# Cross attention: exponentials kept in the scores' PSUM bank, and one VectorE operation that scales both heads

**Profiler page.** One profiled execution on the slowest core, in us unless ns is written; L12 is line 12 of the kernel. 1 busy time (PEld: TensorE's weight loads), 2 busy tenths in 40 slices (PEclk: granted clock), 3 DMA queues, 4 the chain that ended last, 5 costly groups with the idle time before them and its releaser, 6 DMA issues. The chain is left out here.

```text
span 493.7 us, 8036 instructions; the slowest of 8 cores (479.5 to 493.7 us)
## 1 busy us (share of the span) xinstructions
PE 417.2 (84%) x2741; PEld 321.6 (65%) x2741; DVE 321.0 (65%) x654; ACT 223.6 (45%) x609; POOL 209.2 (42%) x198
## 2 busy tenths in 40 slices
PE   0359876996588699899889999999999997778996
PEld 0257543552265376656577899899999987566985
DVE  3405889687379958686336777777777778753432
ACT  1214533343166337474335545655554554425432
POOL 2257859489399800200015456455545444211000
PEclk9957989698759889999999999999999999999999
DMA  7940460000064000000040005002100200000001
GB/s 171 174 112 1 112 177 0 1 0 1 0 220 158 36 1 1 1 2 1 1 191 2 1 1 193 2 1 92 64 2 1 113 0 1 2 0 2 1 0 44
DMA packets 14075, 23.29 MB, mean 47 GB/s; under 512 B 5673, under 2 KB 12526, under 8 KB 13268
## 3 DMA queue, kind: packets, MB, share of 16 engines
q1 hardware_dynamic: 12516, 21.46, 14.5%
q0 software_dynamic: 832, 1.06, 1.1%
q10 hardware_dynamic: 688, 0.26, 0.2%
HBM read 22.24 MB, written 0.52 MB: 46 GB/s over the span
## 5 line engine op out<-in xcount | busy, mean ns | idle before, releaser
L829 POOL TENSOR_TENSOR group_low<-staging,group_high 128x512 fp32r<-128x512 f32 (+1 forms) x18 | 33.2, 1861 | 37.4 <-ACT group_high L1097 37.4
L248 POOL TENSOR_TENSOR q_crossed<-q_crossed,sin_q 96x1024 f32<-96x1024 f32 x16 | 39.8, 2488 | 17.8 <-ACT q_crossed L200 17.8
L366 DVE TENSOR_TENSOR q_straight<-q_straight,q_crossed 96x512 f32<-96x512 f32 x32 | 38.7, 1248 | 9.3 <-POOL q_crossed L248 9.0
L514 PE MATMUL a_weight_ps<-ident,a_weights 128*86 128x128 f32 x192 | 29.6, 294 | 7.6 <-DVE a_weights_t L635 7.6
L570 ACT ACTIVATE a_weights<-a_score_ps,a_peak 128x257 f32<-128x257 f32 x64 | 29.6, 470 | 12.0 <-DVE a_peak L630 11.9
L647 DVE TENSOR_SCALAR a_weights<-a_weights,a_inverse 128x257 f32<-128x257 f32 x64 | 32.3, 547 | 1.1
L514 PEld LDWEIGHTS a_weight_ps<-ident,a_weights 128*86 128x86 f32 x192 | 20.8, 130 | 13.9 <-issue 12.2
L69 PE MATMUL s_vg_ps<-group_low,rows_high 128*128 128x512 f32 x64 | 28.0, 438 | 1.9 <-ACT s_values L1063 1.8
L200 ACT ACTIVATE q_crossed<-q_big_ps 96x1024 f32<-96x1024 f32 x16 | 16.3, 1022 | 28.8 <-PE q_big_ps L71 28.8
L1028 ACT ACTIVATE s_prob<-s_ok 128x256 f32<-128x256 f32 x16 | 6.7, 417 | 47.1 <-DVE s_ok L1158 47.1
L1199 DVE RECIPROCAL s_inv_z<-s_s_ps 128x256 f32<-128x256 f32 x16 | 28.0, 1747 | 0.0
(11 more groups left out here) (264 smaller groups left out, 1283.5 us busy)
## 6 DMA issues: line engine op xcount, KB each, us to landing
staging<-in_slot_w SPq DMA_DIRECT2D x4, 2304.0 KB, 10.9
staging<-in_wq SPq DMA_DIRECT2D x4, 512.0 KB, 13.2
fold_w<-in_xwo_t SPq DMA_DIRECT2D x1, 2048.0 KB, 14.5
staging<-in_ffn_a SPq DMA_DIRECT2D x1, 1856.0 KB, 9.5
staging<-in_wkq SPq DMA_DIRECT2D x4, 384.0 KB, 11.6
staging<-in_ffn_b SPq DMA_DIRECT2D x1, 1344.0 KB, 6.8
staging<-in_ctx POOLq DMA_DIRECT2D x2, 510.0 KB, 11.4
fold_w<-in_wqr_t SPq DMA_DIRECT2D x1, 768.0 KB, 12.8
```

The lines of the kernel that those rows point to most:

```text
L248: pool.tensor_tensor(crossed[h % 2][:, :, :, :], crossed[h % 2][:, :, :, :], over_batches(rotation["sin_q"][:, :, :]), ALU.mult).then_inc( ...
L366: last = dve.tensor_tensor(straight[h % 4][:, c, :, :], straight[h % 4][:, c, :, :], crossed[h % 2][:, 1 - c, :, :], ALU.add)
L514: last = pe.transpose(weight_ps[0:LN, e, c * P:(c + 1) * P], weights[u % NW][:, e, c * LN:(c + 1) * LN], ident[:, :])
L829: pool.tensor_tensor(low, part_of(staging[m % 2], part), high.bitcast(F32), ALU.subtract).then_inc(low_ready[part], 1)
```

**Timings so far.**

| | us |
|---|---|
| time, median of 3 runs (range) | 495.27 (494.31 to 497.08) |
| the profiled execution: its time | 495.61 |
| its span (slowest core, 3) | 493.7 |
| span of the other cores | 479.5 to 492.7 |
| PE, DVE, ACT busy over the span | 417.2, 321.0, 223.6 |
| 137 to 184 us: PE, DVE, ACT, POOL busy; granted clock | 38.82, 38.96, 24.34, 32.53; 0.80 |
| 184 to 236 us: PE, DVE, ACT, POOL busy; granted clock | 48.40, 39.34, 31.71, 4.25; 1.00 |

**Task.**

```python
q_r = einsum('bshq,hqr->bhsr', q_big, W_qr)         # 16 heads, 32 queries per batch entry
k_r = einsum('bld,hdr->bhlr', kv_r, W_kr)           # 257 keys
scores = einsum('bhsr,bhlr->bhsl', q_r, k_r)
attn = softmax(scores, axis=-1)
ctx_c = einsum('bhsl,bld->bhsd', attn, kv_r)
...
x = x + ctx @ Wo.T
```

**Change tried.** The exponentials are written over the scores, in PSUM. VectorE then reads both heads' exponentials from there, multiplies them with the inverse sums (broadcast along the keys) in one `tensor_tensor`, and writes the weights to SBUF; before, two `tensor_scalar` worked in place in SBUF. The scores of unit u now wait until unit u-2 has been scaled, and the wait for a free `weights` buffer moves from ScalarE to VectorE.

```diff
@@ TensorE
                     pe.wait_ge(s["keys_low_ready"], b + 1)
-                    until(pe, s["weighed"], u - 1)
+                    until(pe, s["scaled"], u - 1)
@@ ScalarE
-                    until(act, s["weights_turned"], u - NW + 1)
                     until(act, s["inverted"], u - NW + 1)
                     for e in range(2):
-                        last = act.activation(weights[u % NW][:, e, 0:L], score_ps[u % 2][:, e, 0:L], ACT.Exp, bias=peak[:, u % NW, e:e + 1],
+                        last = act.activation(score_ps[u % 2][:, e, 0:L], score_ps[u % 2][:, e, 0:L], ACT.Exp, bias=peak[:, u % NW, e:e + 1],
                                               accum_out=total[:, u % NW, e:e + 1])
@@ VectorE
                     dve.wait_ge(s["inverted"], u + 1)
-                    for e in range(2):
-                        last = dve.tensor_scalar(weights[u % NW][:, e, 0:L], weights[u % NW][:, e, 0:L], inverse[:, u % NW, e:e + 1], None, ALU.mult)
-                    last.then_inc(s["scaled"], 1)
+                    until(dve, s["weights_turned"], u - NW + 1)
+                    dve.tensor_tensor(weights[u % NW][:, :, 0:L], score_ps[u % 2][:, :, 0:L], inverse[:, u % NW, :].unsqueeze(2).to_broadcast([P, 2, L]),
+                                      ALU.mult).then_inc(s["scaled"], 1)
```

**Forecast.** The prediction took the loop through TensorE's scores and VectorE's scaling as the bound: 12 to 13 us more in the last 17 units, about nothing net earlier, up to 8 us possible from the clock; 508 us, from 500 to 516.

**After the run.** Run time went up by 8.3%.

The changed kernel takes 539.64 us (median; 535.25 to 540.37) against 494.88 us in the same comparison: ratio 1.0832, 95% interval 1.0762 to 1.0902. It is slower by about 45 us, where 13 us were forecast.

What follows compares the result with a forecast made beforehand.

Steps and rivals of the forecast that it cites:

- The wait closes a loop of scores, peak, copy, reciprocal and scaling: TensorE's scores of unit u must wait until VectorE has scaled unit u-2, late in its step, instead of for the exponentials.
- The loop takes 2.9 us at full clock: Unit without context matmuls: 1.45 us peak to scaling, 0.69 scaling, 0.63 scores, about 0.1 handovers; pair 4.73 to about 6.3.
- The new operation takes 0.69 us where the pair took 0.62: VectorE's scaling: one pass over 514 PSUM elements per partition, like the peak, so not stretched while GpSimd works in SBUF.
- In the first part the loop, at 3.1 us per unit: Where GpSimd stretched the scalings (6.9 and about 5.6 us), the loop takes nearly as long, leaving about nothing over.
- The lower clock could add up to 8 us: TensorE's new idle time may lower its granted clock, before 0.80 in 137 to 184 us and 1.00 in 184 to 236.
- the 12 to 13 us forecast for that part: The loop's cost in the last 17 units, at +1.55 us for a pair of units.
- If most of the loop were hidden: Strongest way not to be slower: context and projection hide the loop, stretched scalings' 12.5 us come off, 486 us; faster 0.07.
- The rival that the new arithmetic itself costs the time: Rival in the experiments: exponentials in PSUM cost the time; wait alone 493 to 498 us, scaling first 535 to 541; no chance given.

**Why the prediction had the right loop and the wrong size.**

The main cause of the measured outcome is one semaphore: TensorE's scores now wait for VectorE's scaling, which leaves TensorE idle for 1.54 us in each pair of units (a unit is eight heads of one batch entry, and the stage has 32), and with these gaps TensorE ran at half of its full clock for most of the stage: the mean granted clock fell from 0.91 to 0.68. In the kernel before, with that wait alone added and all arithmetic left as it was, the time is 535.3 us (ratio 1.0807), against 539.64 us for the whole change (1.0832). With five unused matmuls in each gap, 503.3 us.

Point by point:

- *The wait closes a loop of scores, peak, copy, reciprocal and scaling.* Right, and shown by the kernel before with the wait alone, 535.3 us, and from the other side by putting VectorE's scaling ahead of its copy, which takes the copy out of the loop: 502.7 us.
- *The loop takes 2.9 us at full clock, a pair of units 6.3 us instead of 4.73.* Right: in the changed kernel 2.95 us was measured at 206 us of the profile, and 6.12 us for a pair at 249 us.
- *The new operation takes 0.69 us where the pair took 0.62, and is not stretched while GpSimd works.* Right: all 32 took 693 to 695 ns, while the two scalings of a unit had taken up to 3.68 us. The Trainium skill, page "SBUF — State Buffer", section "SBUF: two separate sides", says that VectorE and GpSimd share a pair of ports, held by one instruction at a time. The trace agrees: of the peak, the copy and the scaling, only the scaling went from SBUF to SBUF, and it alone was stretched, in the part where GpSimd worked; the peak, read from PSUM, stayed at 0.68 to 0.69 us.
- *In the first part the loop, at 3.1 us per unit, about eats up what the stretched scalings give back.* Wrong, but through the clock alone: at half clock a unit takes 4.88 us there (9.76 for a pair). With the five unused matmuls in the gap and a clock of 1.00, a unit took 3.01 us there (147.90 to 171.97 us, eight units), and in the kernel before 2.99 us (138.32 to 171.24 us, eleven).
- *The lower clock could add up to 8 us.* This is the step that failed. The mechanism was named, but its size was not worked out from rows. With five unused matmuls filling most of the gap in the changed kernel, the clock of the stage goes from 0.68 to 0.96 and the kernel from 539.6 to 503.3 us. So of the 44.8 us lost, about 36 came with the clock, and about 8 (503.3 against 495.7 before) are left for the wait at nearly full clock, the gain of the unstretched operation included. The 8 us are less than the 12 to 13 us forecast for that part, but at a higher clock than the 0.91 of the kernel before, so that the wait by itself may cost more.
- *If most of the loop were hidden, 12.5 us would come off, for 486 us.* It did not come to this, and the sum is off: 495.3 less 12.5 is 482.8.

A sign of it stood in the profile before: a granted clock of 0.80 in the first half of the stage, and score matmuls of 272 to 417 ns:

```profile
L503 PE MATMUL a_score_ps<-a_keys_t,queries_high x128: 272/280/417, 137.6 to 232.2; 64*128 64x258 f32 x128
```

How much time the lower clock cost there was not measured. A loop that runs through TensorE passes it on: at half clock a pair of units took 9.76 us, at full clock 6.12. In hindsight, as an estimate from these two: sixteen pairs at 3.64 us more each make 58 us if the clock stays down throughout; half of that, as about half of the pairs turned out to run at half clock, on top of the 8 to 13 us of the wait, would have been 532 to 537 us.

The clock was already down when the loop began, before the change too. It came back in the kernel before and not in the changed one; two stretches of the kernel before, then the same two of the kernel after:

```profile
140.00:148.00 8.00, 7.41 (x41) 5.34 (x40) 7.27 (x17) 4.93 (x20) 7.56 (x11) 0.50 0.79 258
150.00:154.00 4.00, 3.26 (x32) 2.13 (x27) 3.93 (x9) 2.74 (x10) 3.72 (x5) 1.00 0.01 4
```

```profile
140.00:148.00 8.00, 4.78 (x31) 3.69 (x32) 4.87 (x10) 4.77 (x15) 7.70 (x10) 0.50 0.80 310
150.00:154.00 4.00, 2.45 (x12) 1.75 (x12) 2.03 (x5) 1.68 (x7) 3.78 (x6) 0.50 0.00 0
```

With five unused matmuls in the gap the clock was also at 1.00 from 150 to 154 us, and with the scaling ahead of the copy from 152 us. So at this place the gaps kept the clock from coming back, rather than bringing it down.

The clock is not decided by the gap alone. In the changed kernel the same loop ran at half clock from 146 to 196 us, and with the same gaps (1.53 us) at full clock from 232 to 250 us. The clock rose near 203 us within a projection, where TensorE worked without a break, fell in the loop behind it near 210 us, rose in the middle of the loop near 230 us, and fell once more from 257 to 261 us. The Trainium skill, page "TensorE: Matmul & The Clock Gate", section "A second HAM failure mode: psum-queue depth-cycling", tells of short idle times between groups of matmuls, frequent enough that the clock goes back and forth between its two levels. The trace agrees, with these four turns in one stage. Over the whole stage, the changed kernel with gaps of 1.54 us had a mean clock of 0.68, the order with gaps of 0.90 us 0.93, and the five unused matmuls with gaps of 0.33 us 0.96. Why the clock held at full speed late in the stage and not early is open. So the runs show that filling or shortening the gap brings the clock back, not which gap it takes to lose it.

The rival that the new arithmetic itself costs the time falls too: with the same operations in the same place, and only VectorE's order of scaling and copy exchanged, the time is 502.7 us, so some 37 us of the 45 are gone.

**What to carry to other kernels.**

A change that holds a buffer until a later engine has read it moves the point of release; follow the release back to the writer, and write down the loop that it closes, with its length, at both levels of TensorE's clock. If TensorE then idles in every turn of the loop, work out the time with all of the loop at half clock too, and let the range reach it. Here gaps of 1.54 us came with half clock for most of the stage, gaps of 0.90 and 0.33 us did not. And look at the order within the engine that releases: what stands ahead of the releasing operation and does not have to be there is part of the loop (here one copy and its wait for the transposes, worth some 37 us).

**What the runs showed of the hardware.**

- Work that nothing uses made the kernel faster: five or ten unused matmuls per pair of units, put where TensorE waited, brought its mean clock in the stage from 0.68 to 0.96 or 0.97, and the time from 539.6 to 503.3 or 514.2 us.
- ScalarE's exponentials took 437 ns each on the mean when written to PSUM and 469 ns when written to SBUF, 128x257 from PSUM in both. The Trainium skill, page "ScalarE: Activation LUTs", section "Step-by-step: what each stage is for", calls PSUM the quicker place for ScalarE to write; the trace agrees.
- A 128x128 matmul of 32-bit operands took 0.24 us at full clock (ten in 2.40 us); it stands in the trace as two records (20 for ten), so an estimate of 0.12 us, made ahead of that run, is the size of one record and half of a matmul.
